# A shorter first weight group that carries the router, and a rearranged end of the attention

## The chip, the cores and the metric

The kernel runs on all 8 cores of one Trainium2 chip. Each core computes one batch row by itself; there are no collectives, and every core loads all the weights of the two feed-forward layers. The metric is the device time of the slowest core, in microseconds (us).

## What is computed

`x` is 8 x 128 x 256 and `ctx` has the same shape, so one core holds one 128 x 256 slice of each. Four residual steps follow one another:

```python
x = x + L0_xattn(layernorm(x), ctx, mask)      # 16 heads of 8 channels, softmax over 256 positions
x = x + L0_ffn(layernorm(x))                   # top 4 of 16 experts (176 units each) + shared expert (704 units) with a sigmoid gate
x = x + L1_xattn(layernorm(x), ctx, mask2)     # softmax(x @ ctx.T / 16) @ ctx
x = x + L1_ffn(layernorm(x))                   # top 8 of 32 experts (96 units each)

# a feed-forward layer, all experts computed densely:
probs = softmax(h @ router_w.T); comb = the top k of probs, normalised to sum 1
y = einsum('nh,ehi->eni', h, w_gate), einsum('nh,ehi->eni', h, w_up)   # silu(gate) * up * comb, then w_down
```

## The kernel before, in words

**Stages.** The first attention ends at about 37 us. Then the experts of layer 0 run until about 74 us, a short second attention until about 79 us, and the experts of layer 1 until the end. Each engine has its own instruction stream, written out by hand, and engines meet at semaphores; nothing else sets the order.

**Experts.** The 3520 hidden units of layer 0 (2816 of the experts, 704 of the shared one) are cut into groups of 512: groups 0 to 5 are full, group 6 has 448. Layer 1 has 6 full groups, 7 to 12. `units_of(j)` and `segments(j)` give the size of a group and its cuts by expert. For each group TensorE does `front` (gate and up, L941: 2 blocks of 6 matmuls, since weights and features are each split into a high and a low fp32r part and three of the four products are summed over two halves of the 256 channels), `turn_units` (4 transposes, L951) and `down` (4 fp32 matmuls of two passes each, L962). ScalarE does `silu` (L490), `units_out` (L496) and most high parts of the weights (L406). VectorE does the low parts (`w_lo`, L316) and `gated` (L685), which multiplies silu(gate), up and the router's weight `comb`. GpSimd (POOL) takes one low part in four. In `experts` TensorE issues `front(0)` gate, `route` (six matmuls of 18 columns for the router and the shared gate, L918 to L920), `front(0)` up, `front(1)`, `front(2)` gate, `turn_units(0)`, and so on, one group ahead. `front(2)` gate waits for `silu(0)`, since both use PSUM bank 0; `turn_units(0)` waits for `gated(0)`, which needs the router's result.

**End of the first attention.** For each of 16 steps (`HEADS`) TensorE computes `scores_for_exp` (L794) and ScalarE takes `exp` (L440). `values(c, s)` (L824) multiplies four pairs of heads into four column strips of the array, 32 weights wide, and waits once for two exps. Two heads' quads share a `half`; when it is complete ScalarE copies it (`copy_half`, L434), and `gather_half` (L834) multiplies the copy by 0/1 matrices of 144 columns: 16 for all softmax sums and 128 for all head channels, both halves accumulated in one PSUM area `ps_read`. After the second half VectorE takes the reciprocals (`by_sum`, L633) and multiplies (`read_t`, L634). Then TensorE applies the centring matrix (L986) on top of what two matmuls with the deviations `h` (L897) left in `ps_turn`, and layer 0 begins. `stay_warm` issues matmuls on zeros (L743).

**Ahead of the readout** VectorE splits the weights of group 2 (`low.until`), splits the routers of both layers (`r_hi`, `r_lo`, L624 and L625) and makes the second attention's mask and `valid` (L628 to L630).

Of the kernel before, what the change touches and what calls it, by code (L numbers as in the profile page):

```python
# [14 lines left out]
ALU = mybir.AluOpType  # L15
# [38 lines left out]
VALUES_LAG = 2  # L54

# [6 lines left out]
AT_R1 = AT_R0 + KT * R0_COLS  # L62
N_LATE = AT_R1 + KT * E1

# [24 lines left out]

def units_of(j):  # L90
    return min(UNITS, FLAT0 - j * UNITS) if j < G0 else UNITS


def segments(j):
# [3 lines left out]
    while at < n:  # L98
        u = (j if j < G0 else j - G0) * UNITS + at
# [34 lines left out]
def program(nc, a, out):  # L134
    with ExitStack() as ctx:
# [3 lines left out]
        def sem(name):  # L139
# [35 lines left out]
        gather = sb("gather", [P, 2, HEADS + P])  # L175
        by_sum = sb("by_sum", [P, KT, HEADS])
# [26 lines left out]
        rT = [[part[:, at:end].rearrange("p (k e) -> p k e", k=KT) for part in (r_hi, r_lo)]  # L203
              for at, end in ((0, AT_R1 - AT_R0), (AT_R1 - AT_R0, N_LATE - AT_R0))]
# [5 lines left out]
        ps_read = ps[0][:, 0:KT * (HEADS + P)].rearrange("p (t n) -> p t n", t=KT)  # L210
        ps_o = ps[3][:, 0:D]
        ps_turn, ps_logits = (ps[2][:, 0:P], ps[6][:, 0:P]), ps[2][:, D:D + E1]
# [320 lines left out]
        def _(dve):  # L533
# [37 lines left out]

            def features_of_values():
# [31 lines left out]
            for i in range(HEADS):  # L604
# [20 lines left out]
            dve.tensor_tensor(r_lo[:, :], routers, r_hi[:, :].bitcast(F32), ALU.subtract).then_inc(routers_split, 1)  # L625

            dve.wait_ge(LD["mask_u8"], 16)
            link(dve.tensor_copy(mask_f[:, :], mask_u8[:, :]))  # L628
            dve.tensor_scalar(mask1[:, :], mask_f[0:1, :], 1.0, MASKED, ALU.subtract, ALU.mult).then_inc(B["mask"], 1)
# [3 lines left out]
            link(dve.reciprocal(by_sum[:, :, :], ps_read[:, :, 0:HEADS]))  # L633
            dve.tensor_tensor(read_t[:, :, :].rearrange("p t (n d) -> p t n d", d=HD),  # L634
                              ps_read[:, :, HEADS:HEADS + P].rearrange("p t (n d) -> p t n d", d=HD),
                              by_sum[:, :, :].unsqueeze(3).to_broadcast([P, KT, HEADS, HD]), ALU.mult).then_inc(A["read"], 1)

            def features(turned, f):
                dve.wait_ge(turned, 2)
# [479 lines left out]
```

## Time and profile before

| | |
|---|---|
| time, median of 2 runs | 115.45 us (115.22 to 115.67) |
| time of the profiled execution | 115.31 us |
| its span, first to last instruction, slowest core | 112.3 us (all cores 111.6 to 112.3) |
| PE matmul busy | 105.7 us, 94% |
| VectorE, ScalarE, POOL busy | 75.7, 65.7, 43.9 us |
| TensorE clock granted | 1.00 on every core |

The span is what the profile shows; the execution's own time is 3.0 us longer (start and end of the program around it). Busy time of an engine that is not waited for says nothing about the end. All rows below are of core 5, the slowest.

### The profile page before, as it was taken

The page shows a single profiled execution, that of the slowest core. Times are in us where ns is not written, and L with a number is a line of the kernel's source. Part 1 is how long each engine was busy: PE and PEld are TensorE (multiplying, and loading weights), DVE is VectorE, ACT ScalarE, POOL GpSimd, SP SyncE. Part 2 cuts the span into 40 slices and gives each one's busy share as a digit, 9 for nine tenths or more (in the row PEclk, how much of TensorE's full clock was granted, in tenths as well). Part 3 has the DMA queues.
Part 4 walks back from the last instruction along what each step waited for, and adds up shares of the span by engine and source line. Part 5 has one row for each costly group of instructions (what it writes and reads, how often), then busy time and mean ns, then how long its engine had stood idle before and what let it go on. Part 6 is the DMA issues. An engine that isn't in the chain of part 4 may idle for free.

```text
span 112.3 us, 1797 instructions; the slowest of 8 cores (111.6 to 112.3 us)
## 1 busy us (share of the span) xinstructions
PE 105.7 (94%) x564; PEld 79.0 (70%) x568; DVE 75.7 (67%) x196; ACT 65.7 (58%) x130; POOL 43.9 (39%) x55
## 2 busy tenths in 40 slices
PE   5999999999997999999999999987999999999990
PEld 2434577556763688888888898844888888888880
DVE  0466999476898468999949478554669999440401
ACT  4156817397963029999674954973169997222300
POOL 7981079895444000297403314050000799200000
PEclk9999999999999999999999999999999999999999
DMA  1989998999999614504999999999991000000001
GB/s 50 162 192 311 320 318 280 349 315 203 289 317 318 260 23 174 185 3 131 239 241 296 330 327 303 311 317 321 327 359 61 0 0 0 0 0 0 0 0 47
DMA packets 6784, 21.56 MB, mean 192 GB/s; under 512 B 884, under 2 KB 1784, under 8 KB 6776
## 3 DMA queue, kind: packets, MB, share of 16 engines
q1 hardware_dynamic: 6632, 21.32, 62.8%
q10 hardware_dynamic: 144, 0.13, 0.4%
q8 instruction: 4, 0.07, 0.2%
q14 instruction: 4, 0.03, 0.1%
HBM read 21.32 MB, written 0.13 MB: 191 GB/s over the span
## 4 chain that ended last, share of the span: by engine, by line
PE 92%; DVE 2%; ACT 2%; issue 1%; DVEq 0%
PE ps L941 32%; PE ps L962 20%; PE ps L743 9%; PE ps L951 5%; PE ps L794 4%; PE ps L783 4%; PE ps L824 4%; PE ps L760 2%; PE ps L808 2%; PE ps L834 1%; PE ps L805 1%; PE ps L986 1%; PE ps L844 1%; PE ps L842 1%; PE ps L758 1%
## 5 line engine op out<-in xcount | busy, mean ns | idle before, releaser
L316 POOL TENSOR_TENSOR w_lo<-raw,w_hi 128x512 fp32r<-128x512 f32 x19 | 31.9, 1691 | 45.1 <-ACT w_hi L406 42.7
L316 DVE TENSOR_TENSOR w_lo<-raw,w_hi 128x512 fp32r<-128x512 f32 x33 | 26.3, 846 | 1.5 <-ACT w_hi L406 1.4
L406 ACT ACTIVATE w_hi<-raw 128x512 fp32r<-128x512 f32 x48 | 27.3, 623 | 0.0
L962 PE MATMUL ps<-w_down,unitT 128*128 128x256 f32 (+1 forms) x104 | 24.5, 380 | 0.0
L941 PE MATMUL ps<-w_hi,hT_hi 128*128 128x512 f32 (+1 forms) x52 | 22.3, 429 | 0.2 <-ACT hT_hi L475 0.2
L685 DVE SCALAR_TENSOR_TENSOR arena<-arena,rout,ps 128x96 f32<-128x96 f32 (+12 forms) x59 | 15.2, 324 | 10.2 <-ACT arena L490 9.8
L962 PEld LDWEIGHTS ps<-w_down,unitT 128*128 128x128 f32 (+1 forms) x104 | 18.8, 190 | 2.4 <-issue 0.3
L941 PE MATMUL ps<-w_lo,hT_hi 128*128 128x512 f32 (+1 forms) x52 | 20.3, 390 | 0.0
L941 PE MATMUL ps<-w_hi,hT_lo 128*128 128x512 f32 (+1 forms) x52 | 16.0, 390 | 0.0
L490 ACT ACTIVATE arena<-ps,rstd 128x512 f32<-128x512 f32 (+1 forms) x13 | 8.7, 682 | 9.7 <-PE ps L941 9.6
L568 DVE TENSOR_REDUCE neg_max<-ps 128x2 f32<-128x512 f32 x16 | 10.8, 690 | 4.8 <-PE ps L783 4.8
L743 PE MATMUL ps<-zeros 128*128 128x512 bf16 x36 | 12.4, 445 | 1.3 <-DVE zeros L583 1.2
L440 ACT ACTIVATE arena<-ps 128x512 f32<-128x512 f32 x16 | 9.2, 596 | 4.2 <-PE ps L794 3.9
L941 PEld LDWEIGHTS ps<-w_hi,hT_hi 128*128 128x128 f32 x52 | 9.8, 188 | 2.2 <-issue 0.6
L941 PEld LDWEIGHTS ps<-w_hi,hT_lo 128*128 128x128 f32 x52 | 9.8, 188 | 2.1
L496 ACT ACTIVATE unitT<-ps 128x512 f32<-128x512 f32 x13 | 7.8, 596 | 5.8 <-PE ps L951 5.4
L941 PEld LDWEIGHTS ps<-w_lo,hT_hi 128*128 128x128 f32 x52 | 9.8, 189 | 1.6
L743 PEld LDWEIGHTS ps<-zeros 128*128 128x128 bf16 x40 | 3.6, 109 | 6.7 <-issue 4.5
L783 PE MATMUL ps<-k_bd,q_st 128*128 128x512 f32 x16 | 7.9, 493 | 0.2
L951 PE MATMUL ps<-late,arena 128*128 128x128 f32 (+1 forms) x52 | 7.8, 272 | 0.0
L951 PEld LDWEIGHTS ps<-late,arena 128*128 128x128 f32 (+1 forms) x52 | 6.4, 140 | 1.6
L794 PE MATMUL ps<-q_st,k_bd 128*128 128x256 f32 x32 | 7.1, 309 | 0.3 <-ACT q_st L430 0.2
(147 smaller groups left out, 108.0 us busy)
## 6 DMA issues: line engine op xcount, KB each, us to landing
raw<-in_weights SPq DMA_DIRECT2D x26, 512.0 KB, 9.4
w_down<-in_weights SPq DMA_DIRECT2D x13, 512.0 KB, 9.5
late<-in_late SPq DMA_DIRECT2D x1, 242.0 KB, 4.7
gather<-in_gather SPq DMA_DIRECT2D x1, 144.0 KB, 11.7
proj<-in_proj ACTq DMA_DIRECT2D x1, 131.0 KB, 3.1
x<-in_x SPq DMA_DIRECT2D x1, 128.0 KB, 2.9
mem<-in_mem SPq DMA_DIRECT2D x1, 128.0 KB, 3.1
out_x<-x SPq DMA_DIRECT2D x1, 128.0 KB, 1.7
```

The lines of the kernel that those rows point to most:

```text
L316: eng.tensor_tensor(piece("lo", j, p), piece("raw", j, p), piece("hi", j, p).bitcast(F32), ALU.subtract).then_inc(lo_done[who], 1)
L406: high = Splitter(act, "A", lambda o, i: act.activation(o, i, ACT.Copy))
L440: act.activation(prob[:, i % PROBS, :], ps_exp(i)[:, :], ACT.Exp, scale=float(HD) ** -0.5).then_inc(A["exp"], 1)
L490: act.activation(gate[:, j % 2, 0:n], ps[j % 2][:, 0:n], ACT.Silu, scale=rstd[:, layer:layer + 1]).then_inc(F["silu"], 1)
L568: dve.tensor_reduce(neg_max[:, c % 2, t, :].rearrange("p (g n) -> p g n", g=PER)[:, pair * PAIR:(pair + 1) * PAIR, ROW_MAX], ps[4 + i % 2] ...
L685: ins = dve.scalar_tensor_tensor(unit[:, j % 2, at:end], gate[:, j % 2, at:end], comb[:, e:e + 1], ps[4 + j % 2][:, at:end], ALU.mult, ALU ...
L743: pe.matmul(ps[bank][:, :], zeros[:, 0:P], zeros[:, :], start=True, stop=True)
L783: pe.matmul(ps[4 + i % 2][:, :], q_st[:, c, t * P:(t + 1) * P], k_bd[:, c, pair * PAIR:(pair + 1) * PAIR, :], start=True, stop=True).then_ ...
L794: m = pe.matmul(ps_exp(i)[:, g * D:(g + 1) * D], k_bd[:, c, pair * PAIR + g, s * P:(s + 1) * P], q2_st[:, c % 2, :], start=True, stop=True)
L941: m = pe.matmul(o, rows_part[:, k, :], weights_part[:, slot, b, k * UNITS:k * UNITS + n], start=(i == 0), stop=(i == len(steps) - 1))
L951: m = pe.transpose(ps[6 + j % 2][0:n, c * P:(c + 1) * P], unit[:, j % 2, c * P:c * P + n], ident)
L962: m = pe.matmul(ps_acc, unitT[0:n, j % 2, u], w_down[0:n, j % DOWN_RING, w], start=(j == first and c == 0), stop=(j == last and c == chunk ...
```

## The change

1. **Group 0 is the short one** (448 units) and group 6 is full. In the gate block of group 0 the 16 router columns and the shared gate's column (padded to 18) stand behind the 448 unit columns, so the gate's six matmuls have 466 columns and leave the logits in PSUM bank 0, columns 448 to 465. The six router matmuls of layer 0 are gone. VectorE waits for the gate block instead of the route.
2. **The gather has 72 columns per half** (8 sums, 64 channels), as each half fills columns of its own. Each half is finished by itself: VectorE's `readout(0)` now stands between the second and third split piece of group 2, `readout(1)` behind the fourth. `gather_half(1)` waits for `readout(0)`, since it writes the same PSUM area.
3. **The deviations' two matmuls** move from between the last two score steps to behind the last `values`, where the copy of the second half is awaited. One `stay_warm` matmul of 512 columns in this stretch is left out.
4. **`values` waits twice**, once for each pair of its matmuls, where it waited once.
5. **The routers' split (now layer 1 alone, 64 columns) and the masks** move on VectorE from ahead of the readout to behind the gating of group 6.
6. On the host, rows of `x`, the columns of Wq and the output are permuted to match; the inputs `gather` and `late` are smaller (144 to 72 KB, 242 to 224 KB).

```diff
+SHORT = FLAT0 - (G0 - 1) * UNITS
 def units_of(j):
-    return min(UNITS, FLAT0 - j * UNITS) if j < G0 else UNITS
+    return UNITS if j else SHORT
+def first_unit(j):
+    return (j - G0) * UNITS if j >= G0 else max(0, SHORT + (j - 1) * UNITS)
...
-        ps_turn, ps_logits = (ps[2][:, 0:P], ps[6][:, 0:P]), ps[2][:, D:D + E1]
+        ps_turn, ps_logits = (ps[2][:, 0:P], ps[6][:, 0:P]), (ps[0][:, SHORT:SHORT + R0_COLS], ps[2][:, D:D + E1])
...
+            def readout(half):
+                rows = slice(half * (P // 2), (half + 1) * (P // 2))
+                dve.wait_ge(A["gathered"], half + 1)
+                link(dve.reciprocal(by_sum[:, half, :, :], ps_read[:, :, 0:HEADS // 2]))
+                dve.tensor_tensor(read_t[:, :, rows].rearrange("p t (n d) -> p t n d", d=HD),
+                                  ps_read[:, :, HEADS // 2:].rearrange("p t (n d) -> p t n d", d=HD),
+                                  by_sum[:, half, :, :].unsqueeze(3).to_broadcast([P, KT, HEADS // 2, HD]),
+                                  ALU.mult).then_inc(A["read"], 1)
...
+            low.until(EARLY_GROUPS + 0.5)
+            readout(0)
             low.until(EARLY_GROUPS + 1)
-            link(dve.tensor_copy(r_hi[:, :], routers))
...
-            link(dve.tensor_reduce(valid[:, :], mask_f[:, :], AX, ALU.max))
-            dve.wait_ge(A["gathered"], 1)
...
+            readout(1)
...
-                pe.wait_ge(A["exp"], PER * c + PAIR * (s + 1))
                 for g in range(PER):
+                    if g % PAIR == 0:
+                        pe.wait_ge(A["exp"], PER * c + PAIR * s + g // PAIR + 1)
...
                 pe.wait_ge(A["half_copied"], half + 1)
+                if half:
+                    pe.wait_ge(A["read"], half)
...
-                elif i == HEADS + 2:
-                    stay_warm(WARM_HEAD, 5)
...
-                n, slot = units_of(j), j % RING
+                slot = j % RING
                 for b, bank, free, done in [((0, 0, "silu", "g"), (1, 4, "gated", "u"))[b] for b in blocks]:
+                    n = units_of(j) + (R0_COLS if j == b == 0 else 0)
...
                 front(first, [0], R[layer], aside)
-                route(layer, R[layer])
+                if layer:
+                    route(R[layer])
...
+                if layer == 0:
+                    for_second_layer()
                 low.until(last + 1 + BETWEEN)
```

TensorE's queue at the end of the attention, before: `arena` holds the exps, `zeros` is the warm-up operand, `late` the identity.

```order
L824 MATMUL ps<-arena,v_pad 32x256 [waits a_exp]
L824 MATMUL ps<-arena,v_pad 32x256 x3
L743 MATMUL ps<-zeros 128x512
L794 MATMUL ps<-q_st,k_bd 128x256 x2
L897 MATMUL ps<-late,h 128x128 [waits a_deviation]
L897 MATMUL ps<-late,h 128x128 [waits a_exp]
L794 MATMUL ps<-q_st,k_bd 128x256 x2
L824 MATMUL ps<-arena,v_pad 32x256 [waits a_exp]
...
L834 MATMUL ps<-gather,halves 128x144 [waits a_half_copied]
L834 MATMUL ps<-gather,halves 128x144
L743 MATMUL ps<-zeros 128x512 x4
```

The same place in the changed kernel:

```order
L815 MATMUL ps<-q_st,k_bd 128x256 x4
L846 MATMUL ps<-arena,v_pad 32x256 [waits a_exp]
L846 MATMUL ps<-arena,v_pad 32x256
L846 MATMUL ps<-arena,v_pad 32x256 [waits a_exp]
L846 MATMUL ps<-arena,v_pad 32x256
...
L919 MATMUL ps<-late,h 128x128 [waits a_deviation]
L919 MATMUL ps<-late,h 128x128 [waits a_exp]
L858 MATMUL ps<-gather,halves 128x72 [waits a_read,a_half_copied]
L858 MATMUL ps<-gather,halves 128x72
L764 MATMUL ps<-zeros 128x512 x4
```

The last two score steps now stand next to each other, and the deviations behind the last values.

TensorE's queue at the start of layer 0, before, from the last two matmuls of the gate block of group 0 to the up block:

```order
L941 MATMUL ps<-w_hi,hT_lo 128x512 [waits r0_hT_lo]
L941 MATMUL ps<-w_hi,hT_lo 128x512
L918 MATMUL ps<-r_hi,hT_hi 128x18 [waits r0_hT_lo,routers_split]
L919 MATMUL ps<-r_lo,hT_hi 128x18
L920 MATMUL ps<-r_hi,hT_lo 128x18
L918 MATMUL ps<-r_hi,hT_hi 128x18
L919 MATMUL ps<-r_lo,hT_hi 128x18
L920 MATMUL ps<-r_hi,hT_lo 128x18
L941 MATMUL ps<-w_hi,hT_hi 128x512 [waits lo_P,hi_A]
```

and in the changed kernel:

```order
L962 MATMUL ps<-w_hi,hT_lo 128x466 [waits r0_hT_lo]
L962 MATMUL ps<-w_hi,hT_lo 128x466
L962 MATMUL ps<-w_hi,hT_hi 128x448 [waits lo_P,hi_A]
L962 MATMUL ps<-w_lo,hT_hi 128x448
L962 MATMUL ps<-w_hi,hT_hi 128x448
```

The six narrow matmuls are gone, and both blocks are shorter.

VectorE's queue from the second piece of group 2 on, in the changed kernel (before, the four rows of L313 and L316 stood together, and L624 to L630 followed them):

```order
L319 CAST w_hi<-raw 128x512 [waits ld_w2_0]
L322 TENSOR_TENSOR w_lo<-raw,w_hi 128x512 [waits hi_V]
L582 RECIPROCAL by_sum<-ps 128x16 [waits a_gathered]
L583 TENSOR_TENSOR read_t<-ps,by_sum 128x2x64 [waits dve_chain]
L319 CAST w_hi<-raw 128x512 [waits ld_w2_1]
L322 TENSOR_TENSOR w_lo<-raw,w_hi 128x512 [waits hi_V]
L319 CAST w_hi<-raw 128x512 [waits ld_w2_1]
L582 RECIPROCAL by_sum<-ps 128x16 [waits a_gathered]
L583 TENSOR_TENSOR read_t<-ps,by_sum 128x2x64 [waits dve_chain]
L646 CAST hT_hi<-ps 128x128 [waits n1_turned]
```

The first readout stands inside the weight splits, and nothing is left between the last split and the second readout.

## Rows read from the trace of the kernel before

**Rows 1.** The page: busy time by engine; granted TensorE clock in 40 slices.

```profile
PE 105.7 (94%) x564; PEld 79.0 (70%) x568; DVE 75.7 (67%) x196; ACT 65.7 (58%) x130; POOL 43.9 (39%) x55
PEclk9999999999999999999999999999999999999999
```

**Rows 2.** Chain of waits, end of the attention: start us, length us, what.

```profile
33.01 0.44 PE ps L897 x4
...
33.72 0.61 ACT arena L440
...
34.37 0.68 PE ps L824 x8
...
35.08 0.39 ACT halves L434
...
35.51 0.77 PE ps L834 x4
...
37.34 1.13 PE ps L986 x8
```

**Rows 3.** The same chain: `front` of a full and of the 448-unit group.

```profile
60.31 2.75 PE ps L941 x12
...
65.23 2.43 PE ps L941 x12
```

**Rows 4.** Timeline of PE: after two `values` (start us, length us, engine, line, operation).

```profile
25.21 0.39 PE L805 MATMUL ps<-q_st,ident_r 128*128 128x256 f32 x1
25.43 0.61 PE L808 MATMUL ps<-late,neg_max 128*128 128x128 f32 x4
...
32.38 0.39 PE L743 MATMUL ps<-zeros 128*128 128x512 bf16 x1
```

**Rows 5.** Timeline of ACT: the last four exps.

```profile
31.68 1.09 ACT L440 ACTIVATE arena<-ps 128x512 f32<-128x512 f32 x2 [0.59 <-PE ps L794]
33.04 1.27 ACT L440 ACTIVATE arena<-ps 128x512 f32<-128x512 f32 x2 [0.27 <-PE ps L794]
```

**Rows 6.** Timeline of PE: the first and last router matmul of layer 0 and what follows.

```profile
40.17 0.17 PE L918 MATMUL ps<-r_hi,hT_hi 128*128 128x18 f32 x1
...
40.64 0.26 PE L920 MATMUL ps<-r_hi,hT_lo 128*128 128x18 f32 x1
40.75 0.48 PE L941 MATMUL ps<-w_hi,hT_hi 128*128 128x512 f32 x1
41.07 0.40 PE L941 MATMUL ps<-w_lo,hT_hi 128*128 128x512 f32 x1
```

**Rows 7.** Groups by line and form, 29 to 47 us: busy us, mean ns.

```profile
L645 DVE TENSOR_TENSOR hT_lo<-ps,hT_hi 128x128 fp32r<-128x128 f32 x2 | 0.5, 280 | 0.0
L634 DVE TENSOR_TENSOR read_t<-ps,by_sum 128x256 f32<-128x256 f32 x1 | 0.4, 425 | 0.0
```

**Rows 8.** Timelines of ACT, DVE and PE: `silu(0)`, `gated(0)`, `front(2)` gate, `turn_units(0)`.

```profile
43.49 0.69 ACT L490 ACTIVATE arena<-ps,rstd 128x512 f32<-128x512 f32 x1
...
44.65 1.00 DVE L685 SCALAR_TENSOR_TENSOR arena<-arena,rout,ps 128x176 f32<-128x176 f32 x3
...
44.94 0.39 PE L941 MATMUL ps<-w_hi,hT_hi 128*128 128x512 f32 x1
...
46.31 0.60 PE L951 MATMUL ps<-late,arena 128*128 128x128 f32 x4
```

**Rows 9.** Timelines of DVE and POOL: what moves, and where it goes.

```profile
33.94 0.21 DVE L624 CAST r_hi<-late 128x100 fp32r<-128x100 f32 x1
34.18 1.38 DVE L625 TENSOR_TENSOR r_lo<-late,r_hi 128x100 fp32r<-128x100 f32 x1
...
36.38 0.36 DVE L633 RECIPROCAL by_sum<-ps 128x32 f32<-128x32 f32 x1 [0.24 <-PE ps L834]
...
34.17 1.27 POOL L316 TENSOR_TENSOR w_lo<-raw,w_hi 128x512 fp32r<-128x512 f32 x1 [2.09 <-DVE w_hi L313]
...
71.52 1.90 DVE L316 TENSOR_TENSOR w_lo<-raw,w_hi 128x512 fp32r<-128x512 f32 x3 [1.41 <-ACT w_hi L406]
```

More of the change, by code:

```diff
@@ L54 @@
 VALUES_LAG = 2
+GATHERED = HEADS // 2 + P // 2
 AT_WK, AT_WQ = 0, P
@@ L202, in program @@
         r_hi, r_lo = sb("r_hi", [P, N_LATE - AT_R0], F32R), sb("r_lo", [P, N_LATE - AT_R0], F32R)
-        rT = [[part[:, at:end].rearrange("p (k e) -> p k e", k=KT) for part in (r_hi, r_lo)]
-              for at, end in ((0, AT_R1 - AT_R0), (AT_R1 - AT_R0, N_LATE - AT_R0))]
+        rT = [part[:, :].rearrange("p (k e) -> p k e", k=KT) for part in (r_hi, r_lo)]
         comb = rout[:, 5, :]
@@ L887, in _ @@
                     gather_half(0)
[L888 to L889 removed]
                 if m >= 0 and m % PER == 0:
                     scores_for_exp(m)
[L892 to L899 removed]
+            values(QUADS - 1, KT - 1)
+            pe.wait_ge(A["deviation"], 1)
+            for k in range(KT):
+                if k:
+                    pe.wait_ge(A["exp"], HEADS - 3)
+                pe.matmul(ps_turn[k], h[:, k * P:(k + 1) * P], ident, start=True, stop=False, skip_group_check=True)
+            gather_half(1)
             def turn(i, rows):
@@ L1086, in rows, with spread @@
         return w.reshape(-1, D)
+    def spread(w, axis, between):
+        first, rest = np.split(w, [SHORT], axis)
+        pads = [(0, 0), (0, 0)]
+        pads[axis] = (0, UNITS - SHORT - between.shape[axis])
+        return np.concatenate([first, np.pad(between, pads), rest], axis)
+    none = np.zeros((D, 0), np.float32)
     weights = np.concatenate([
-        groups_of(np.concatenate([flat(a["L0_ffn_w_gate"]), a["L0_ffn_sh_gate"]], 1),
-                  np.concatenate([flat(a["L0_ffn_w_up"]), a["L0_ffn_sh_up"]], 1),
-                  np.concatenate([rows(a["L0_ffn_w_down"]), a["L0_ffn_sh_down"]], 0)),
+        groups_of(spread(np.concatenate([flat(a["L0_ffn_w_gate"]), a["L0_ffn_sh_gate"]], 1), 1,
+                         np.concatenate([a["L0_ffn_router_w"].T, a["L0_ffn_sh_gate_w"]], 1)),
+                  spread(np.concatenate([flat(a["L0_ffn_w_up"]), a["L0_ffn_sh_up"]], 1), 1, none),
+                  spread(np.concatenate([rows(a["L0_ffn_w_down"]), a["L0_ffn_sh_down"]], 0), 0, none.T)),
         groups_of(flat(a["L1_ffn_w_gate"]), flat(a["L1_ffn_w_up"]), rows(a["L1_ffn_w_down"]))])
@@ L1117 @@
     result = run_bass_kernel_spmd(nc, maps, core_ids=list(range(CORES)))
-    return np.stack([result.results[b]["out_x"] for b in range(CORES)])
+    return np.stack([by_head(result.results[b]["out_x"]) for b in range(CORES)])
```

79 lines of the change are left out of this document (38 added, 41 removed).

## The prediction, made before the changed kernel was run

> **What bounds the kernel now.** I read the page first: TensorE is busy 94% of the span, and the clock is full in all 40 slices [rows 1]. So an edit is worth what it takes off TensorE's queue, or off the one stretch where TensorE is itself late. The chain of waits shows that stretch. From 33.7 to 37.3 us it leaves TensorE three times: for the last exp, for the copy of the second half, and for reciprocal and product on VectorE, between the gather's end at 36.3 and 37.34 [rows 2]. From 38.5 to 74 us it is TensorE alone, group after group [rows 3]. Hence two accounts: the hand-offs before the centring matmuls at 37.34, and the matmuls removed after them. The changed parts of layer 1 are none, and its stretch (74 to 112 us) is taken over as it is.
>
> **The last exps.** Of the last four exps on ScalarE the first two are back to back: 1.09 for two of 0.60, so one starts 0.49 after the other. The third starts at 33.04 after an idle 0.27 waiting for its scores, and the last at 33.72, 0.68 behind it [rows 5], because the deviations' 0.44 stands between their scores on TensorE [rows 2]. With the deviations moved, scores 15 follow scores 14 directly and are ready before ScalarE is free: the last exp then comes 0.49 to 0.50 behind the third, a gain of 0.18. The warm-up matmul takes TensorE from 32.38 on, and was what stood between `values` and scores 14 [rows 4]. It costs 0.32 in its 512 columns and exposed weight load, but without it scores 14 meet the exposed weight load themselves: after another `values` the first matmul of 256 columns is followed 0.22 later (25.21 to 25.43) [rows 4] where 0.11 is the pace. So I take 0.12 of gain for the third exp. Its ends are 0 and 0.27, the whole idle time [rows 5]. Sum for the last exp: 0.30 (0.18 to 0.45). The second wait in `values` lets the first pair go during the last exp. The four strips run side by side (eight passes in 0.68 [rows 2]), so two strips need the same two rounds as four: gain about 0.
>
> The deviations now take their 0.44 under the copy. From the end of `values` (34.37 + 0.68) to the gather at 35.51 TensorE had 0.46 free, with the copy's 0.39 in it [rows 2]. The 0.44 just fits, so they cost 0 (up to 0.1 with an exposed weight load).
>
> **The gather.** Its four passes take 0.77 [rows 2] from start to result. At 144 columns a pass follows another after 0.12. The router's passes of only 18 columns follow one another after (40.64 - 40.17)/4 or so, 0.11 [rows 6]: below some 130 columns a pass is bound by its weight load and no longer by its columns. So 72 columns save 0.01 on each of the later passes, and 0.06 each on the first and on the time until the last result is out: 0.13. Bounds: 0.05, if only the pace changes, and 0.24, half of 4 x 0.12. The Trainium skill, "TensorE: Matmul & The Clock Gate", section "Back-to-back issue gap", gives a gap of the columns at 2.4 GHz plus 2.5 ns; by that the gather would gain the whole 0.24. The row with 18 columns speaks for the weight load instead, and I take the row. The first half's gather I count at nothing, since the score step queued behind it waits for ScalarE's copy of the queries.
>
> **Reciprocal and product.** The product shrinks from 256 to 128 elements per partition: 0.425 against 0.280 for the same form at 128 [rows 7], gain 0.14. The reciprocal of 32 elements takes 0.36 [rows 9]; half the elements save between 0 and 0.18, I take 0.08, as short instructions on this engine have a fixed part (280 against 425 ns for half). Together 0.22. The first half's readout, some 0.6 us, lies before the last splits: VectorE is free of them at 33.94 + 0.6 = 34.6 and the second gather's result comes at about 35.9. `gather_half(1)` waits for that first readout, done by about 33.2, also early enough.
>
> **What moves away from here.** VectorE went from r_hi at 33.94 to an idle 0.24 before the reciprocal at 36.38 [rows 9]: it was done at 36.14, with 1.2 us of that being r_lo, held while POOL ran 34.17 to 35.44 [rows 9]. It cost nothing before, but with the gather's result at 35.9 it would be 0.2 late, so without the move 0.2 of the sum would be missing. The five instructions without that stall take 2.20 - 1.2 = 1.0. In their new place VectorE has 1.41 of idle, waiting for ScalarE [rows 9], and POOL has no piece there. Cost 0; if that cover failed by the whole 1.0, the three splits would end at 71.52 + 1.90 + 1.0 = 74.4 and hold the end of layer 0, now at 73.9, by 0.5.
>
> First account: 0.30 + 0.13 + 0.22 = **0.65** (0.37 to 0.93 by the bounds).
>
> **Layer 0.** The six router matmuls: first at 40.17, the next weight matmul at 40.75 and its successor 0.32 later where 0.23 is the pace of 512 columns (2.75/12) [rows 3, 6]. So 0.58 + 0.09 = 0.67 leaves TensorE. The 18 columns ride in six matmuls. 64 columns in 12 matmuls are worth 2.75 - 2.43 = 0.32 [rows 3], so 18 in 6 are worth 0.045. That the short group stands first only moves 0.32 from the end of the layer to its start. Net 0.63. By the same page's gap formula, with its 25 ns floor for narrow matmuls, six would be worth only 0.15; the trace has 0.11 for each.
>
> **Where the gain meets a new wait.** TensorE now reaches the later steps of group 0 earlier than ScalarE and VectorE do. Both of those follow the attention's result, not the router's matmuls, as the scale from the moments came last: they move by 0.65 + 0.04. TensorE at `front(2)` gate moves by 0.65 + 0.67 + 0.32 - 0.045 = 1.60. Before, `silu(0)` ended at 43.49 + 0.69 = 44.18 and TensorE came at 44.94, a margin of 0.76 [rows 8]. After: 43.44 (0.05 more for 64 columns less) against 43.34, so TensorE stands 0.13 with the hand-over of 0.03. At `turn_units(0)`: gating ended at 45.65, TensorE came at 46.31 [rows 8]. After: 45.65 - 0.69 - 0.07 = 44.89, plus 0.04, against 46.31 - 1.60 + 0.13 = 44.84: another 0.09. Together 0.22 lost (0 to 0.4). Further on TensorE is one group ahead of what it needs, and I count nothing. Weight transfers are released by TensorE's own `down`, so they move with it.
>
> **Sum.** 0.65 + 0.63 - 0.22 = 1.06. Against the profiled execution's own 115.31: 114.25. That execution is 0.14 below the median, 115.45, from which it gives 114.4. I forecast **114.3**, 1% faster. About 2% is what a measurement of this kernel tells from no change.
>
> **Rivals.**
> *A wait takes the gain (114.9).* If ScalarE's table load and silu or the exps' chain come later than I placed them, the stalls reach 0.4 or more, and the first account falls to its lower end: 0.37 + 0.63 - 0.4 = 0.6. For: the margins I use are 0.1. Against: each is from a row. 0.13.
> *No stalls, whole gather (113.7).* 0.93 + 0.63 = 1.56, if the weight load does not bind at 72 columns and the exp starts as soon as ScalarE is free. 0.09.
> *The second wait in `values` breaks the side-by-side run (116.2).* There are 8 calls. Each now takes 0.57 to 0.68 in two rounds of four passes [rows 2]. A round is then about 0.24. If a wait between the pairs makes the third strip start behind the second pass of the first pair, each call has one more round: 8 x 0.24 = 1.9, on TensorE's path in a stretch where TensorE is the chain, and 115.31 - 1.06 + 1.9 = 116.2. It decides from 0.13 per call, where the gain is gone. For: the matmuls are issued in order, and the skill's same page, section "Step-by-step: what each phase is for", says that only weight loads are pulled ahead, matmuls stay in program order. Against: the semaphore is already there in six of the eight calls, and L808, where each matmul waits, keeps the 0.11 pace (four passes in 0.61 with the drain [rows 4]). 0.06.
> *The short first group does nothing.* Its 0.32 returns in group 6; that is in the sum.
>
> **Numbers.** Forecast 0.72, the rivals 0.13, 0.09 and 0.06. The range has the first three: 113.5 (the 113.7 and 0.2 for the spread of runs) to 115.2 (the 114.9 and the same), 8 in 10 or better. Faster by over 2% needs below 113.1, outside every account here but not by much: 0.03. Slower by over 2% needs more than two extra rounds per `values` call or a lowered clock: 0.02. The rest, 0.95, is within 2%.
>
> **What would show it.** The centring matmuls at 36.7 instead of 37.34; the last exp 0.5 behind the third; no idle in VectorE's way at the second readout, reciprocal about 0.28 and product 0.28; up block of group 0 directly behind the gate block; TensorE idle of about 0.1 each before `front(2)` gate and `turn_units(0)`; r_lo at about 69 to 71 us taking 0.2, not 1.4. Wrong would be: a `values` call of 0.8 or more, deviations that end after the half's copy, granted clock below full between 33 and 38 us, or the first x_added of layer 0 waiting for VectorE's splits.

## The result: 0.5% faster, half of what was forecast

| | before | after |
|---|---|---|
| time, median of runs, us | 115.22 (11 runs) | 114.68 (12 runs) |
| profiled execution, us | 115.31 | 114.73 |
| span of a core, mean over the eight cores and the undisturbed runs, us | 112.15 | 111.75 |

The ratio of the times is 0.995, 95% interval 0.9931 to 0.9969. The forecast was 114.3, 1.06 below the profiled execution of before; measured is 0.54 in the time and 0.40 in the mean span. The time lies inside the range, the gain is half of the sum, and it is smaller than the 2% which the prediction took as what a measurement tells from no change, though its interval leaves out 1. So the question is where the other half went.

In some executions a core runs at a lower granted clock and takes some per cent longer (119.4 us at 0.943 of the full clock in one of them); ratios and mean spans leave these out, medians of times don't.

The mean span of a core is the sharper measure: each run has eight spans, and the mean of five runs or more has a standard error of 0.02 to 0.05. Beside it stands, in the table below, where the microseconds are: the starts of matmuls in the profiled execution, each stretch the median over the eight cores. It begins at the first half's gather, so that the cores' different starts don't enter, and ends with the start of layer 1's last down matmul.

| stretch of TensorE, us | before | after | difference | forecast |
|---|---|---|---|---|
| first half's gather to the centring matmuls | 6.84 | 6.10 | -0.74 | -0.65 |
| centring to `down(0)` | 11.23 | 10.65 | -0.58 | -0.73 |
| `down(0)` to `down(1)` | 4.94 | 5.35 | +0.41 | 0 |
| `down(1)` to the last down product of layer 0 | 20.03 | 20.27 | +0.24 | +0.32 |
| from there to the first weight matmul of layer 1 | 5.29 | 5.29 | 0 | 0 |
| layer 1's groups | 30.46 | 30.70 | +0.24 | 0 |
| whole stretch | 78.79 | 78.36 | -0.43 | -1.06 |

(The forecast's column is its own terms: -0.63 of layer 0, +0.22 of new waits, and the 0.32 of the short group, which moves from the fourth row to the second.) The first account is all there, and more. The loss is in the third and the last row, on TensorE, in places where the forecast had counted nothing.

### The profile after

The page of the kernel after, busy time by engine and the granted clock in 40 slices. This is core 5. The page in [rows 1] is of core 2, with four matmul records missing; core 5 itself had 568 matmuls and 105.6 us in the kernel before. So TensorE has seven matmuls fewer, six of the router and one warm-up, and yet 0.7 more busy time, at the same full clock. That is a first hint that its own instructions got slower.

```profile
PE 106.3 (95%) x561; PEld 78.2 (70%) x561; DVE 74.3 (66%) x198; ACT 65.5 (58%) x130; POOL 43.9 (39%) x55
PEclk9999999999999999999999999999999999999999
```

The chain of waits of core 5, which answers to [rows 2]: start, length, what. It no longer leaves TensorE between the value matmuls and the centring ones (L1008), which start at 36.76 in the chain and 36.66 in the timeline, where 36.7 was forecast. The wait for VectorE has not gone, though: warm-up matmuls (L764) fill it. The centring starts 0.15 after the end of VectorE's product, on all eight cores, in both kernels; only that product ends earlier. The deviations (L919) follow the values. In the timeline the second gather starts at 35.23, 0.28 earlier than in [rows 2].

```profile
33.18 1.57 PE ps L846 x16
34.75 0.64 PE ps L919 x4
35.39 0.51 PE ps L858 x4
35.90 0.86 PE ps L764 x4
36.76 1.04 PE ps L1008 x8
```

ScalarE's last exps, core 5, answering to [rows 5]. The idle 0.27 in front of the third has shrunk to 0.14 (31.75 + 1.09 to 32.98), and the last two follow one another at ScalarE's own pace (1.09 for two, not 1.27). The half's copy then takes 0.39 from 34.79 and is done before the deviations are.

```profile
31.75 1.09 ACT L446 ACTIVATE arena<-ps 128x512 f32<-128x512 f32 x2 [0.60 <-PE ps L815]
32.98 1.09 ACT L446 ACTIVATE arena<-ps 128x512 f32<-128x512 f32 x2
34.79 0.39 ACT L440 ACTIVATE halves<-ps 128x256 f32<-128x256 f32 x1 [0.72 <-PE ps L846]
```

VectorE and GpSimd of core 5 around the second half's readout, answering to [rows 9]. VectorE now stands idle for 1.36 before the reciprocal. The reciprocal takes 0.26 instead of 0.36, the product 0.29 instead of 0.42.

```profile
34.15 0.42 DVE L319 CAST w_hi<-raw 128x512 fp32r<-128x512 f32 x1
35.93 0.26 DVE L582 RECIPROCAL by_sum<-ps 128x16 f32<-128x16 f32 x1 [1.36 <-PE ps L858]
36.23 0.29 DVE L583 TENSOR_TENSOR read_t<-ps,by_sum 128x128 f32<-128x128 f32 x1
...
34.72 1.27 POOL L322 TENSOR_TENSOR w_lo<-raw,w_hi 128x512 fp32r<-128x512 f32 x1 [2.59 <-DVE w_hi L319]
```

TensorE of core 5 in group 0, answering to [rows 6] and [rows 8]. The router's matmuls are gone: the up block (448 columns) stands directly behind the gate block (466). `front(2)` should follow at 43.40, two passes after 42.94, and starts at 43.56, with its successor 0.31 later instead of 0.23: a stall of 0.16 and an exposed weight load of 0.08. In front of `turn_units(0)` at 45.05 there is none. The last row is `silu(0)` on ScalarE, for which `front(2)` waits: it ends at 43.42, and `front(2)` starts 0.144 later, on all eight cores.

```profile
38.96 0.59 PE L962 MATMUL ps<-w_hi,hT_lo 128*128 128x466 f32 x2
39.39 0.36 PE L962 MATMUL ps<-w_hi,hT_hi 128*128 128x448 f32 x1
...
42.94 0.63 PE L962 MATMUL ps<-w_hi,hT_lo 128*128 128x512 f32 x2
43.56 0.47 PE L962 MATMUL ps<-w_hi,hT_hi 128*128 128x512 f32 x1
43.87 0.40 PE L962 MATMUL ps<-w_lo,hT_hi 128*128 128x512 f32 x1
...
45.05 0.60 PE L972 MATMUL ps<-late,arena 128*128 128x128 f32 x4
...
42.78 0.64 ACT L496 ACTIVATE arena<-ps,rstd 128x448 f32<-128x448 f32 x1
```

TensorE and its weight loads at the end of `down(0)`, core 5. The last chunk of the short group has 64 rows; its two passes load 64x128 each. They and the next front each stand behind an idle stretch of 0.33 of the loads. Eight passes at the pace of the 128-row ones, 0.216, would end at 49.04; `front(3)` starts at 49.33 and its second matmul 0.33 later instead of 0.23. That is 0.39 in all, the third row of the table.

```profile
47.31 2.09 PE L983 MATMUL ps<-w_down,unitT 128*128 128x256 f32 x8
49.33 0.50 PE L962 MATMUL ps<-w_hi,hT_hi 128*128 128x512 f32 x1
49.66 0.40 PE L962 MATMUL ps<-w_lo,hT_hi 128*128 128x512 f32 x1
...
48.70 0.29 PEld L983 LDWEIGHTS ps<-w_down,unitT 64*128 64x128 f32 x2 [0.33 <-issue]
49.33 0.19 PEld L962 LDWEIGHTS ps<-w_hi,hT_hi 128*128 128x128 f32 x1 [0.33 <-ACT w_hi L412]
```

The chain in layer 1, core 5, a row of 24 weight matmuls and one of 12. First the kernel before, then after. No line of this stretch was changed, and the clock is full in both.

```profile
81.45 5.56 PE ps L941 x24
...
95.95 2.75 PE ps L941 x12
```

```profile
80.85 5.70 PE ps L962 x24
...
95.50 2.79 PE ps L962 x12
```

Taken over all eight cores and both layers, a weight matmul of 512 columns starts 229.0 ns after its predecessor in the kernel before, and 232.7 ns in the kernel after (mean of the distances without a wait; no core is more than 0.3 off). The fp32 passes of the down products keep 216 ns. There are 144 such matmuls of full width, half of them in layer 1: 144 x 3.7 ns is 0.53, 0.27 for layer 1.

In these matmuls hT_hi and hT_lo are the stationary operand, which a load (PEld) brings into the array ahead of each matmul, and the expert weights stream past it. What else differs there is where tiles lie. `late` has 36 columns fewer and `gather` half the width, so every tile behind them moved down in SBUF: hT_hi from byte 215680 of a partition to 214944, and hT and hT_lo with it. The weights (raw, w_hi, w_lo) stayed. So theory A: the pace of the weight matmuls depends on where their stationary operand lies. Theory B: it belongs to the chip, to the run or to the other contents of the weights.

### The profile page after: what moved, and what is told of

Its sections match the earlier page's. It is cut to its first block, busy times and chain, and to the rows that moved or that the text cites. A ratio compares the mean times of both kernels' runs of the same rounds, so it can differ in the third digit from the quotient of the medians.

```text
span 112.0 us, 1788 instructions; the slowest of 8 cores (111.3 to 112.1 us)
## 1 busy us (share of the span) xinstructions
PE 106.3 (95%) x561; PEld 78.2 (70%) x561; DVE 74.3 (66%) x198; ACT 65.5 (58%) x130; POOL 43.9 (39%) x55
## 4 chain that ended last, share of the span: by engine, by line
PE 94%; ACT 1%; DVE 1%; issue 1%
PE ps L962 33%; PE ps L983 20%; PE ps L764 10%; PE ps L972 5%; PE ps L815 5%; PE ps L846 4%; PE ps L804 4%; PE ps L781 2%; PE ps L829 2%; PE ps L1008 1%; PE ps L826 1%; PE ps L866 1%; PE ps L868 1%; PE ps L779 1%; ACT q_st L436 1%
## 5 line engine op out<-in xcount | busy, mean ns | idle before, releaser
L962 PE MATMUL ps<-w_hi,hT_hi 128*128 128x512 f32 (+2 forms) x52 | 22.4, 431 | 0.2 <-ACT hT_hi L481 0.2
L695 DVE SCALAR_TENSOR_TENSOR arena<-arena,rout,ps 128x96 f32<-128x96 f32 (+10 forms) x59 | 15.2, 327 | 11.1 <-ACT arena L496 10.5
L962 PE MATMUL ps<-w_lo,hT_hi 128*128 128x512 f32 (+2 forms) x52 | 20.5, 394 | 0.0
L962 PE MATMUL ps<-w_hi,hT_lo 128*128 128x512 f32 (+2 forms) x52 | 16.2, 392 | 0.0
L764 PE MATMUL ps<-zeros 128*128 128x512 bf16 x39 | 13.2, 440 | 1.3 <-DVE zeros L599 1.2
L764 PEld LDWEIGHTS ps<-zeros 128*128 128x128 bf16 x39 | 3.5, 111 | 6.0 <-issue 3.8
```

Source lines behind the costliest of these rows:

```text
L695: ins = dve.scalar_tensor_tensor(unit[:, j % 2, at:end], gate[:, j % 2, at:end], comb[:, e:e + 1], ps[4 + j % 2][:, at:end], ALU.mult, ALU ...
L764: pe.matmul(ps[bank][:, :], zeros[:, 0:P], zeros[:, :], start=True, stop=True)
L962: m = pe.matmul(o, rows_part[:, k, :], weights_part[:, slot, b, k * UNITS:k * UNITS + n], start=(i == 0), stop=(i == len(steps) - 1))
```

## The experiments

All times are medians, each against the kernel before on the same chip. The table shows the stretches as above (the fifth, 5.29 or 5.30 in all, is left out); "pace" is the mean distance of two weight matmuls.

| kernel | ratio, 95% | mean span | gather to centring | to down(0) | to down(1) | to last down | layer 1 | pace, ns |
|---|---|---|---|---|---|---|---|---|
| before | 1 | 112.15 | 6.84 | 11.23 | 4.94 | 20.03 | 30.46 | 229.0 |
| after | 0.9931-0.9969 | 111.75 | 6.10 | 10.65 | 5.35 | 20.27 | 30.70 | 232.7 |
| e1 after, hT +32 bytes | 0.9937-0.9969 | 111.81 | 6.10 | 10.65 | 5.35 | 20.29 | 30.74 | 233.3 |
| e2 before, hT +32 | 1.0030-1.0066 | 112.69 | 6.84 | 11.39 | 4.97 | 20.15 | 30.74 | 233.3 |
| e3 after, full last chunk | 0.9897-0.9936 | 111.33 | 6.10 | 10.65 | 4.95 | 20.27 | 30.69 | 232.7 |
| e4 after, deviations back | 0.9929-0.9961 | 112.08 | 6.41 | 10.64 | 5.35 | 20.27 | 30.70 | 232.7 |
| e5 after, hT +96 | 0.9942-0.9975 | 111.81 | 6.10 | 10.64 | 5.35 | 20.29 | 30.71 | 232.6 |
| e6 after, hT at its old place | 0.9906-0.9944 | 111.54 | 6.10 | 10.63 | 5.32 | 20.20 | 30.53 | 230.1 |
| e7 before, hT +64 | 1.0015-1.0046 | 112.63 | 6.84 | 11.38 | 4.96 | 20.12 | 30.74 | 233.3 |
| e8 = e3 with e6 | 0.9896-0.9927 | 111.13 | 6.10 | 10.63 | 4.95 | 20.20 | 30.53 | 230.2 |
| e9 before, deviations behind | 0.9962-1.0000 | 111.95 | 6.63 | 11.23 | 4.94 | 20.03 | 30.51 | 229.2 |
| e10 after, one wait in `values` | 0.9917-0.9965 | 111.79 | 6.13 | 10.64 | 5.35 | 20.27 | 30.70 | 232.7 |
| e11 after, preparation early | 1.0006-1.0044 | 112.51 | 6.79 | 10.64 | 5.35 | 20.27 | 30.70 | 232.7 |
| e12 = e3, all tiles at old places | 0.9875-0.9930 | 110.99 | 6.10 | 10.61 | 4.95 | 20.15 | 30.48 | 229.5 |

### Where the stationary operand lies

```diff
+        pad = sb("pad", [P, 8])
         hT = sb("hT", [P, KT, P])
         hT_hi = sb("hT_hi", [P, KT, P], F32R)
```

> The changed kernel with an unused tile of 32 bytes per row ahead of the turned rows hT, hT_hi and hT_lo in SBUF, which brings them from 32 modulo 64 back to 0 modulo 64, where they lay in the kernel before (the smaller late and gather tiles had shifted them). Theory A (the smaller half of the saving went into the pace of the weight matmuls, and the pace goes by where the stationary operand lies): a front of 24 matmuls takes 5.56 again and not 5.70, some 144 matmuls of 512 columns win 4 ns each, so about 0.6 us less than the changed kernel: 114.1 us, ratio 0.990. Theory B (the slower pace is of the chip or of the run, or comes from the weights' contents): no difference from the changed kernel, 114.7 us, ratio 0.995, fronts of 5.70.

Measured 114.65, ratio 0.9953: no gain. The form of A in that text, 64 bytes, is out.

> The kernel before with the same unused 32 bytes ahead of hT, which puts hT_hi and hT_lo at 32 modulo 64. Nothing else changes. Theory A: fronts of 5.70 instead of 5.56, some 0.6 us slower than before, 115.8 us, ratio 1.005. Theory B: the kernel before, 115.2 us, ratio 1.000.

Measured 115.68, ratio 1.0048, against 115.8 expected by A. The mean span grew by 0.54 and the pace went to 233.3. In this kernel nothing is changed but 32 unused bytes, which move hT, hT_hi, hT_lo and the tiles behind them. So B is out, and A holds in its first half: the place counts. Whether it is the place of hT_hi and hT_lo, or of a tile behind them (the router's small tiles, unitT), which moved in all these kernels too, this does not tell. The chain of core 0 in layer 1 shows it at one glance, beside 5.56 and 2.75 of the kernel before:

```profile
81.43 5.69 PE ps L942 x24
...
91.13 2.80 PE ps L942 x12
```

The next three used the same tile with `[P, 24]`, `[P, 184]` (both after) and `[P, 16]` (before).

> The changed kernel with 96 unused bytes per row ahead of hT, so that hT_hi and hT_lo lie at 0 modulo 128, as they do in the kernel before (in the run with 32 bytes they lay at 64 modulo 128 and the pace stayed at some 232 ns). Theory A1 (what counts is 128 bytes): the twelve matmuls of a front and the 24 of two fronts take 2.77 and 5.56 again, the time falls by 0.5 to 0.6 from the changed kernel, to 114.1 us, ratio 0.990. Theory A2 (what counts is a longer period, or where hT lies against another tile, so that only the old place brings it back): no change, 114.65 us, ratio 0.995. Theory B (not the place of hT at all) is already out by the kernel before with 32 bytes, which lost 0.5.

> The changed kernel with 736 unused bytes ahead of hT: hT, hT_hi, hT_lo, the router's tiles and unitT lie at exactly the addresses that they have in the kernel before, the tiles in front of them stay shifted. A1 and A2 both: the old pace of 227 to 231 ns and 114.1 us, ratio 0.990. Theory C (the pace goes by a tile in front of hT, the arena with its gate and unit rows above all): 114.65 us, ratio 0.995, and the slow pace.

> The kernel before with 64 unused bytes ahead of hT (0 modulo 64, 64 modulo 128). A1: the slow pace, fronts of 5.70 instead of 5.56, 115.7 us, ratio 1.005, as with 32 bytes. If 64 bytes were what counts: 115.2 us, ratio 1.000.

e5 measured 114.68 (0.9959), e6 114.33 (0.9925), e7 115.66 (1.0031). The chains of core 5 in layer 1, of e5, e6 and e7 in turn:

```profile
80.90 5.67 PE ps L963 x24
```

```profile
80.82 5.57 PE ps L963 x24
```

```profile
81.58 5.69 PE ps L942 x24
```

A1 is out by e5: 0 modulo 128 is as slow as the changed kernel. e6 brings most of the pace back (5.57, 230.1 ns), with theory C, a tile in front of hT, left for the rest of 1.1 ns. None of the kernels moves the tiles behind hT alone, so that hT_hi and hT_lo are what counts is likely (they are the operands of these matmuls), not shown. Over all kernels hT_hi lay at 128 modulo 256 in the fast ones (before, e6, e8, e9, e12) and at 0, 160 or 192 modulo 256 in the slow ones. The weights lie at 128 modulo 256 themselves. Whether 256 is the period, and whether it is the place against that of the weights which counts, no run here tells.

The Trainium skill, "TensorE: Matmul & The Clock Gate", section "Step-by-step: what each phase is for", says that TensorE has two ports to read SBUF, so that loading the next weights takes no bandwidth from the running matmul. No run here shows whether the loads take bandwidth. What the runs do show is that the pace of such a stream is not fixed by its instructions and the clock: with only the place of the loaded operand and of the tiles behind it changed, it went from 229.0 to 233.3 ns.

### The chunk of 64 rows

```diff
-                    n = min(P, units_of(j) - c * P)
-                    m = pe.transpose(ps[6 + j % 2][0:n, c * P:(c + 1) * P], unit[:, j % 2, c * P:c * P + n], ident)
+                    m = pe.transpose(ps[6 + j % 2][:, c * P:(c + 1) * P], unit[:, j % 2, c * P:(c + 1) * P], ident)
...
-                    m = pe.matmul(ps_acc, unitT[0:n, j % 2, u], w_down[0:n, j % DOWN_RING, w],
+                    m = pe.matmul(ps_acc, unitT[:, j % 2, u], w_down[:, j % DOWN_RING, w],
```

> The changed kernel with the last chunk of the short group turned and multiplied with all 128 rows instead of 64 (the 64 rows more meet rows of zeros in the down weights). More work by count, 0 by time if a 128-row matmul costs what a 64-row one does. Theory A (switching from 128 rows to 64 and back costs TensorE about 0.1 us each time, at the chunk of the down product of group 0 and of the first matmul behind it): 0.15 to 0.25 us faster than the changed kernel, 114.5 us, ratio 0.993, and the stretch of down(0) and front(3) shorter by that. Theory B (the pause there belongs to the wait for the copied units or to the weights of front(3)): the changed kernel's time, 114.7, ratio 0.995.

Measured 114.19, ratio 0.9917; the mean span fell by 0.42 and the stretch from `down(0)` to `down(1)` from 5.35 to 4.95, with nothing else moving. The mean span's 0.42 is about twice what A gave; the pause went with the 64-row shape, so B is out. TensorE and its loads at the same place of core 5:

```profile
47.30 1.89 PE L981 MATMUL ps<-w_down,unitT 128*128 128x256 f32 x8
48.85 0.58 PE L962 MATMUL ps<-w_hi,hT_hi 128*128 128x512 f32 x1
49.27 0.40 PE L962 MATMUL ps<-w_lo,hT_hi 128*128 128x512 f32 x1
...
47.20 1.60 PEld L981 LDWEIGHTS ps<-w_down,unitT 128*128 128x128 f32 x8
48.82 0.19 PEld L962 LDWEIGHTS ps<-w_hi,hT_hi 128*128 128x128 f32 x1
```

The load of `front(3)` now goes out at 48.82, under the last down pass, instead of at 49.33; both idle stretches of 0.33 are gone. Twice as many rows multiplied, and 0.4 us less.

The Trainium skill, "TensorEngine Tiling (Array Packing)", section "Key Properties", says that changing the tiling mode drains TensorE. By that rule the array empties before the 64-row pass and again behind it, and the trace agrees: the weight loads at 48.70 and 49.33 each stand behind 0.33 of idle, and in the kernel before the 64-row load of `down(6)` and the load behind it do so too:

```profile
73.22 0.29 PEld L962 LDWEIGHTS ps<-w_down,unitT 64*128 64x128 f32 x2 [0.33 <-issue]
73.84 0.10 PEld L743 LDWEIGHTS ps<-zeros 128*128 128x128 bf16 x1 [0.33 <-issue]
```

Both repairs together:

> The changed kernel with both repairs: all 128 rows in the last chunk of the short group (0.45 faster than the changed kernel when alone) and 736 unused bytes ahead of hT. If the two losses are separate, they add: 114.65 - 0.45 - 0.55 = 113.65 us, ratio 0.986, which is about what the first two accounts of the prediction give without its new waits. If the pace isn't brought back: 114.2 us, ratio 0.991, as with the full chunk alone.

Measured 114.21, ratio 0.9912: the time that the full chunk had alone, and which the text gave for the case that the pace stays slow. But the pace was brought back (230.2 ns), and the spans do add (111.75 as changed, 111.33 and 111.54 with one repair, 111.13 with both), and the stretches too, but the placement is worth 0.2, not 0.55, and the chunk 0.42. The expectation took both from differences of times, which are uncertain by 0.2.

### The hand-offs in front of the centring matmuls

```diff
+                elif i == HEADS + 2:
+                    stay_warm(WARM_HEAD, 5)
...
+                if i == HEADS + LAG - 2:
+                    pe.wait_ge(A["deviation"], 1)
+                    for k in range(KT):
...
+                        pe.matmul(ps_turn[k], h[:, k * P:(k + 1) * P], ident, start=True, stop=False, skip_group_check=True)
             values(QUADS - 1, KT - 1)
-            pe.wait_ge(A["deviation"], 1)
-            for k in range(KT):
...
-                pe.matmul(ps_turn[k], h[:, k * P:(k + 1) * P], ident, start=True, stop=False, skip_group_check=True)
             gather_half(1)
```

> The changed kernel with the deviations' two matmuls and the warm-up matmul put back among the last groups of exponentials, as in the kernel before; all else as changed. If the prediction's term 'last exps' holds, the last value matmuls end 0.30 us later, and the centring with them: 115.0 us, ratio 0.998. The rival is that the last exponentials are set by ScalarE alone (the exp of group 14 waits 0.18 for its scores in the kernel before, the scores of 15 are late by less): then 0.1 at most, 114.8 us.

The centring came 0.31 later, the mean span grew by 0.33, as expected. The time didn't: 114.47, ratio 0.9945. What lies outside the spans (time less mean span) was 2.43 in these five runs, where it was 2.65 to 3.07 in all others. ScalarE's last exps in this kernel, core 5, have the idle stretch and the 1.27 of [rows 5] again:

```profile
31.11 1.09 ACT L446 ACTIVATE arena<-ps 128x512 f32<-128x512 f32 x2 [0.59 <-PE ps L815]
32.47 1.27 ACT L446 ACTIVATE arena<-ps 128x512 f32<-128x512 f32 x2 [0.28 <-PE ps L815]
```

The mirror image, in the kernel before:

> The kernel before with one part of the change alone: the deviations' two matmuls stand behind the last value matmuls, and the warm-up matmul in front of the last exponentials' scores is left out. It mirrors the run in which both were put back into the changed kernel: there the centring came 0.31 later after the first half's gather (6.41 instead of 6.10), and the cores' spans grew by 0.33, but the time didn't. Theory A (the term 'last exps' of 0.30 is real, and the odd time came from what lies outside the spans): the centring 0.30 earlier, mean span of a core 111.85 instead of 112.15, time 114.9, ratio 0.9975. Theory B (the term is real in a profiled execution alone): spans in the unprofiled executions as before, time 115.2.

Measured 114.93, ratio 0.9981; span 111.95, 0.20 less. The second gather starts 0.31 earlier (4.70 instead of 5.01 after the first), but the centring only 0.21, because VectorE isn't ready. Here, on core 5, it comes to the reciprocal without an idle stretch, straight from the mask's reduction:

```profile
34.06 1.38 DVE L625 TENSOR_TENSOR r_lo<-late,r_hi 128x100 fp32r<-128x100 f32 x1
...
35.75 0.27 DVE L630 TENSOR_REDUCE valid<-mask_f 128x1 f32<-128x128 f32 x1
36.05 0.36 DVE L633 RECIPROCAL by_sum<-ps 128x32 f32<-128x32 f32 x1
```

Both runs give the term its size in the spans, so A; why e4 had less time outside them stays open.

```diff
             low.until(EARLY_GROUPS + 1)
+            link(dve.tensor_copy(r_hi[:, :], routers))
...
+            link(dve.tensor_reduce(valid[:, :], mask_f[:, :], AX, ALU.max))
             readout(1)
...
-                if layer == 0:
-                    for_second_layer()
```

> The changed kernel with VectorE's preparation for the second layer (router weights split, mask) back in front of the second half's reciprocal, as in the kernel before. The prediction says that without the move 0.2 would be missing, since VectorE would come late to the second half's readout (its parts took 1.38 for the low part of the router alone where GpSimd had the port). Expected: second reciprocal later by up to 0.8, centring 0.2 later, spans 111.95 instead of 111.75, 114.9 us, ratio 0.997. Rival: VectorE is done with it in time and nothing moves.

Measured 115.45, ratio 1.0025: slower than the kernel before. The centring comes 0.69 later than in the changed kernel (6.79 after 6.10), the mean span grows by 0.76. VectorE and GpSimd of core 5 (on this core the value matmuls end 0.66 earlier, counted from the start of the span, than in the kernel after, so the times are to be read with 0.66 added):

```profile
33.83 0.19 DVE L642 CAST r_hi<-late 128x64 fp32r<-128x64 f32 x1
34.05 0.23 DVE L643 TENSOR_TENSOR r_lo<-late,r_hi 128x64 fp32r<-128x64 f32 x1
34.20 1.29 DVE L645 CAST mask_f<-mask_u 128x128 f32<-128x128 uint8 x1
35.52 0.21 DVE L646 TENSOR_SCALAR mask<-mask_f 1x128 bf16<-1x128 f32 x1
35.67 0.27 DVE L647 TENSOR_REDUCE valid<-mask_f 128x1 f32<-128x128 f32 x1
35.97 0.26 DVE L582 RECIPROCAL by_sum<-ps 128x16 f32<-128x16 f32 x1
...
34.06 1.34 POOL L322 TENSOR_TENSOR w_lo<-raw,w_hi 128x512 fp32r<-128x512 f32 x1 [2.58 <-DVE w_hi L319]
```

The stall has gone over from r_lo to the mask's cast: 1.29 for an instruction that takes 0.22 when GpSimd is quiet. It ends at 35.49, 0.09 behind GpSimd's split; in [rows 9] r_lo ends at 35.56, 0.12 behind it. So in either order one instruction of VectorE is held until that split is over. No other part of the change that was undone alone cost as much.

```diff
-                for g in range(PER):
-                    if g % PAIR == 0:
-                        pe.wait_ge(A["exp"], PER * c + PAIR * s + g // PAIR + 1)
+                pe.wait_ge(A["exp"], PER * c + PAIR * (s + 1))
+                for g in range(PER):
```

> The changed kernel with one wait ahead of a call of the value matmuls for both pairs of exponentials, as in the kernel before, instead of one ahead of each pair. The prediction counted the split at nothing, with a rival by which the second wait breaks the side-by-side run of four matmuls (it would then be faster here by up to 1.5). Theory A: the split helps only in the last call, whose first four matmuls may start under the last exponentials, and there the gather's and the deviations' matmuls follow anyway: 0 to 0.2 slower than the changed kernel (114.7 to 114.9, ratio 0.995 to 0.997). Rival: 0.2 or more faster.

Measured 114.55, ratio 0.9941; mean span 111.79, centring 0.03 later than in the changed kernel. The split wait is worth 0.03 and costs nothing.

### All tiles at their old places, and the full chunk

```diff
         late = sb("late", [P, N_LATE])
+        pad_late = sb("pad_late", [P, 40])
...
         gather = sb("gather", [P, 2, GATHERED])
+        pad_gather = sb("pad_gather", [P, 144])
```

> The changed kernel with all 128 rows in the last chunk of the short group, and with unused bytes behind late (160) and behind gather (576), so that every tile up to the router's lies at its address of the kernel before. With hT alone at its old place (736 bytes ahead of it) the matmuls of a front took 230.5 ns on average and not 228.9. Theory A (the rest of the pace belongs to another tile that moved, the arena with gate and unit rows for one): 228.9 ns, a further 0.2 us, mean span 110.95 instead of 111.13, 114.0 us, ratio 0.9895. Theory B (what is left of the pace isn't a matter of places): spans 111.13 as in the kernel with hT alone at its place, 114.2 us, ratio 0.991.

Measured 114.10, ratio 0.9902 (0.9875 to 0.9930): the fastest kernel of the study. Its mean span is 110.99, 1.16 below the kernel before and 0.76 below the changed one. Layer 1 takes 30.48, as before the change (30.46), and the pace is 229.5 ns. In the chain of core 5:

```profile
80.30 5.57 PE ps L964 x24
```

Against e8, with hT alone at its old place, 0.7 ns of the pace and 0.14 of the span came back: theory A, within what the spans can tell (0.05), though which of the moved tiles it is was not tried.

## Why the prediction was half right

**Near the forecast in size.** The last exps: 0.30 forecast, 0.31 in e4, and 0.31 for the second gather in e9. The gather, its result and the readout: 0.35 forecast, 0.39 measured (second gather to centring, 1.83 before and 1.44 after). By parts, which leave 0.06 of it over: the reciprocal fell by 0.10 (forecast 0.08), the product by 0.13 (0.14), and the gather's busy time from 0.77 to 0.67 (forecast 0.13). The gather goes by its weight loads, as the row with 18 columns had it; at half the columns it did not lose half of its pace. Two figures beside the sum are slips, and neither enters the 1.06. The upper ends of the first account's terms add up to 1.01, not 0.93 (0.45 + 0.24 + 0.14 + 0.18). And by the gap formula of the Trainium skill, "TensorE: Matmul & The Clock Gate", section "Back-to-back issue gap", 72 columns less are an estimated 30 ns a pass, 0.12 for the four passes and not 0.24. r_lo took 0.23 in its new place, and the end of layer 0 did not wait for VectorE's splits.

The idle before `x_added` shows that last point, on core 5: 0.31 for TensorE's down product, with the preparation in front of the splits, inside idle time.

```profile
69.71 0.23 DVE L702 TENSOR_TENSOR r_lo<-late,r_hi 128x64 fp32r<-128x64 f32 x1
...
71.13 1.90 DVE L322 TENSOR_TENSOR w_lo<-raw,w_hi 128x512 fp32r<-128x512 f32 x3 [0.61 <-ACT w_hi L412]
73.34 0.49 DVE L732 TENSOR_TENSOR x<-x,ps 128x128 f32<-128x128 f32 x2 [0.31 <-PE ps L983]
```

**The first step that failed: "That the short group stands first only moves 0.32 from the end of the layer to its start."** I priced the short group by its fronts, 2.43 against 2.75, and never looked at its last chunk, which has 64 rows. That chunk cost TensorE some 0.2 at the end of layer 0 (the two rows below), where no weight matmul follows it: TensorE then waits for VectorE's sum `x`. In group 0 it stands directly in front of `front(3)`, whose first weight load it exposes as well, and costs 0.40 (e3). So the move lost 0.2 on balance, and the row that would have told me is the timeline of the weight loads in the last down product of layer 0.

The last 16 down passes of layer 0 in the chain of core 5, in the kernel before, with the 64-row chunk, and after, without it:

```profile
70.26 3.67 PE ps L962 x16
```

```profile
69.85 3.47 PE ps L983 x16
```

**The second: "its stretch (74 to 112 us) is taken over as it is".** The program there is the same, the addresses aren't. Layer 1 lost 0.24, and layer 0 some 0.1 more: e12 against e3 gives back 0.36 in the stretches and 0.34 in the spans. In the kernel before the same 0.6 can be lost with 32 unused bytes (e2: 78.79 becomes 79.39). Nothing in the trace of before shows this cost, since that kernel is at a good place; the diff shows that tiles shrink.

**The third, which didn't enter the sum: "without the move 0.2 of the sum would be missing".** It was 0.69 (e11). I had VectorE done at 36.14, but left out what the change itself puts into its queue ahead of that, the first half's readout, for which the paragraph before had 0.6. With it VectorE ends at 36.7 against the gather's 35.9. The term was safe in the kernel as changed and mis-sized as a reason. Nor is the mechanism tied to r_lo: the mask's cast was held in its place.

**The fourth, a size: "so TensorE stands 0.13 with the hand-over of 0.03".** silu(0) ends 6.75 after the first centring matmul starts (median over the cores), as forecast (43.44 less 36.69). But `front(2)` starts 0.144 behind that end, on all eight cores, so the hand-over cost 0.11 more than its term. That the stall of 0.16 and the 0.08 of weight load come out at 0.24, beside 0.22 for both waits, is in part luck: TensorE came to this wait later than forecast, since `front(1)` took 0.07 longer (2.79 instead of 2.72), and the second wait, priced at 0.09, did not come. The kernel before had shown the price in another place: the centring starts 0.15 behind VectorE's product there.

With these: 1.06 forecast, + 0.09 for the first account, - 0.2 for the chunk, - 0.36 for the places, - 0.15 for the rest of layer 0's first stretch (of which 0.04 is in the 0.36). That gives 0.48, beside 0.43 in the stretches, 0.40 in the spans and 0.54 in the time. The rest of that first stretch, some 0.11, is the hand-over behind silu(0).

**The rivals.** "A wait takes the gain (114.9)" is a rival near in size (the measured time lies between it and the forecast), but not in its mechanism: the waits are 0.24 where that rival needs 0.4, and the first account is at 0.74, not at its lower end. The second wait in `values` breaks nothing (e10). "No stalls, whole gather" is out: there is a stall, and the gather won 0.10 of the 0.24.

## What to carry to other kernels

When a tile in front of others shrinks or grows, compare the pace of an unchanged stretch of matmuls before and after; if it differs at the same clock, put the stationary operand back to its old place with unused bytes and measure again. Fill a last chunk of fewer than 128 rows with rows of zeros in its weights where another matmul follows directly: in e3 the extra rows cost nothing and the change of shape had cost 0.40. Price a hand-over between engines from a row of the same kernel: here it took 0.15 at two places, from the producer's end to the matmul's start. And when a hand-off gets shorter, work out again when each engine in it is free, with what the same edit adds to its queue.

## What the runs showed of the hardware that was not expected

- Moving hT, hT_hi, hT_lo and the tiles behind them by 32 bytes changed the distance of 512-column weight matmuls from 229.0 to 233.3 ns, and the time of a kernel of 115.2 us by 0.5 us (e2). With 64 bytes (e7) the pace was the same 233.3 ns, with the full clock granted on every core. Fast were places at 128 modulo 256, slow those at 0, 160 and 192. The fp32 down passes kept 216 ns throughout.
- Two passes with a 64-row stationary operand among 128-row ones cost 0.40 us where a weight matmul follows (e3: 5.35 becomes 4.95), though they multiply half the rows. On core 5 the two passes and the matmul behind them start 0.31 to 0.32 apart, where 128-row passes start 0.216 apart.
- A matmul that waits for another engine's result started 0.144 us after the end of silu(0) and 0.146 after the end of VectorE's product, the same within 0.002 on all eight cores.
- Differences of 0.3 us are not to be had from the medians of five runs: e4 has a mean span 0.33 longer than the changed kernel and a time 0.2 shorter. The differences of the mean spans from the kernel before agree with those of the stretches within 0.11 in all kernels of the table.
